# A softmax layer's batch loop written out, and four rearrangements in the stages around it

### Which function is being tuned?

```
x = x + ln(softmax_attention(ln(x), W_qkv, b_qkv, W_proj, b_proj))   # 16 heads of 16, causal
x = x + ln(ffn(ln(x), weight, disha))
x = x + ln(linear_attention_block(ln(x), ...))                       # 16 heads of 64, causal, then GELU MLP
x = x + ln(top2_of_8_experts(ln(x), Wg, W1, b1, W2, b2))             # capacity 1.05, then weighted sum
```

### Which lines change?

Five edits. (1) The softmax layer's hardware loop over turns 1 to 6 becomes a Python loop, so the turns are written out one after the other on all engines. (2) The head norm of batch 0 is computed in the constants block, ahead of the wait for the bias columns. (3) In the linear layer, the first scores of a group stand ahead of the last transposition of the group before and of the wait for the last three QK units; and the division of the last of a group's 16 chunks goes from ScalarE (four instructions) to VectorE (one). (4) In the expert stage, the load of the next weights is issued after the rows of the second row group, not the first. (5) x3 is written straight to the output tensor. In the combining stage seven of the 16 groups are added to it by an accumulating DMA from GpSimd, nine are added by VectorE and stored as before, and there are three sets of norm buffers in place of two.

```diff
+BY_TRANSFER = tuple(range(0, 13, 2))
+BY_VECTOR = tuple(g for g in range(N // P // 4) if g not in BY_TRANSFER)
...
-    x3_dram = nc.dram_tensor("x3_scratch", (N, D), F32).ap()
+    x3_dram = out_rows
...
+                dve.wait_ge(x_loaded, 16)
+                for j in range(TT):
+                    last = nc.vector.bn_stats(ln_h.stats[:, j, :], x_in[:, j, :])
+                chain_h.mark(last)
+                ln_h.sum_first(dve, 0, chain_h)
+                ln_h.sum_second(dve, 0, chain_h)
+                ln_h.sum_third(dve, 0, chain_h)
                 dve.wait_ge(load, 16 * (8 + 8 * HB))
...
+                    if h2 == 0:
+                        ln_h.power(pool, 0, 0)
+                        ln_h.wait_power(pool, 0, 0)
...
-            with eng.Fori(1, B - 1) as b:
+            for b in range(1, B - 1):
                 turn(b, GU_TURN, RU_TURN, True, True)
...
-                with sp.Fori(1, B - 2) as b:
+                for b in range(1, B - 2):
                     turn(b, GU_TURN, True, True, True)
...
+                    if j == G4 - 1:
+                        NUM.wait_evacuated(pe, g, NCH - 2)
                     NUM.wait_evacuated(pe, g, j * NG + NG - 1)
...
+                    G.wait_evacuated(pe, g, U["QK"] + NP + 3)
+                    score(g, 0)
                     if not first:
                         turn_last(g, g - 1, U)
 
                     for u in range(U["QK"] + NQK - R, U["QK"] + NQK):
                         G.wait_evacuated(pe, g, u)
-                    score(g, 0)
...
+                        if n == NCH - 1:
+                            den_chain.wait(dve, g)
+                            nc.vector.tensor_tensor(
+                                o[:, j % 2, g4 * 4 * DH1:(g4 + 1) * 4 * DH1].rearrange(
+                                    "p (h d) -> p h d", d=DH1),
+                                num[:, :, 0:DH1],
+                                den[:, n % 2, 1, :].rearrange("p (h a) -> p h a", a=1).broadcast_to(
+                                    [P, 4, DH1]), ALU.mult).then_inc(NUM.evacuated[NUM.slot(n)], 1)
...
-                        if q % NGR == 0 and (e2 == 0 or more):
+                        if q % NGR == 1 and (e2 == 0 or more):
...
-    LNS, LOADS = 2, 4
-    LAG = 1
+    LNS, LOADS = 3, 4
...
+                def add(g):
+                    pool.wait_ge(normed, g + 1)
+                    nc.gpsimd.dma_start(ov[g], flat(y[:, g, :, :]), accum_op=ALU.add).then_inc(added, 16)
+
                 for g in range(NG):
                     lns[g % LNS].power(pool, 0, g // LNS)
+                    if g - 1 in BY_TRANSFER:
+                        add(g - 1)
...
-                    if g >= LAG:
-                        finish(g - LAG)
-                for g in range(NG - LAG, NG):
-                    finish(g)
+                    if g - 1 in BY_VECTOR:
+                        finish(g - 1)
+                finish(NG - 1)
```

More of the change, by code:

```diff
@@ L156, in build @@
         sb("e_weights_place", [P, NW, HALF])
-        experts(nc, ident, rows_dram, raw, raw_loaded, W1, b1, W2, b2, sums_dram, x3_dram, held)
-        combine(nc, minus_half, sums_dram, x3_dram, held, out_rows)
+        x3_loaded = whole.enter_context(nc.semaphore("x3_loaded"))
+        experts(nc, ident, rows_dram, raw, raw_loaded, W1, b1, W2, b2, sums_dram, x3_dram, held, x3_loaded)
+        combine(nc, minus_half, sums_dram, x3_dram, held, x3_loaded, out_rows)
 def load_weights(sp, W1, W2, e, raw, raw_loaded):
@@ L358, in softmax_layer @@
         x_loaded = sem("a_x_loaded")
+        head_norm = sem("a_head_norm_applied")
+        chain_h = Chain(sem, "a_head_chain", 3)
+        ln_h = LayerNorm(nc, ctx, sem, "a_ln_head", TT, 1, minus_half, on_act=True)
         w_raw = x_res[:, :, :].rearrange("p j d -> p (j d)")[:, 0:CD * 2 * D].rearrange(
@@ L427, in _ @@
                     pool.wait_ge(made, 3 + h2)
+                    if h2 == 0:
+                        ln_h.power(pool, 0, 0)
+                        ln_h.wait_power(pool, 0, 0)
+            @block.scalar
+            def _(act):
+                ln_h.wait_power(act, 0, 0)
+                for j in range(TT):
+                    last = ln_h.apply(j, x_in[:, j, :], x_in[:, j, :])
+                    if j % 2 == 1:
+                        last.then_inc(head_norm, 1)
+                act.wait_ge(head_norm, TT // 2)
             @block.tensor
@@ L502, in softmax_layer @@
         split_hi, split_done = sem("a_split_high"), sem("a_split_done")
-        head_norm = sem("a_head_norm_applied")
         tail_norm = sem("a_second_norm_applied")
@@ L518, in cuts @@
             return k // NSEG * len(CUT) + CUT.index(k % NSEG) + 1
-        chain_h = Chain(sem, "a_head_chain", 3)
         chain_t = Chain(sem, "a_tail_chain", 3 * 3)
-        ln_h = LayerNorm(nc, ctx, sem, "a_ln_head", TT, 1, minus_half, on_act=True)
         ln_t = LayerNorm(nc, ctx, sem, "a_ln_tail", TT, 3, minus_half, on_act=True)
@@ L843, in before @@
                 def before():
-                    for i in range(4):
-                        head_apply(0, i)
                     for what in H_SEQ:
@@ L938, in before @@
                 def before():
-                    ln_h.power(pool, 0, 0)
                     for i in range(4):
@@ L1109, in before @@
                 def before():
-                    head_statistics(0, range(TT))
-                    summed(ln_h, 0, chain_h)
                     for i in range(4):
@@ L1755, in group @@
                             for n in range(2, NG):
-                                divide(g, (j + 1) * NG + n)
+                                if (j + 1) * NG + n < NCH - 1:
+                                    divide(g, (j + 1) * NG + n)
                     if not last_group:
@@ L2178, in _, with experts @@
                     locate(NGR - 1, step)
-def experts(nc, ident, rows_dram, raw, raw_loaded, W1, b1, W2, b2, sums_dram, x3_dram, held):
+def experts(nc, ident, rows_dram, raw, raw_loaded, W1, b1, W2, b2, sums_dram, x3_dram, held,
+            x3_held):
     MH = HE // P
@@ L2258, in experts @@
         y_gone = sem("e_y_gone")
-        x3_held = sem("e_x3_held")
         assert NQ % RING == 0
@@ L2337, in _ @@
                 xv = token_rows(x3_dram)
-                for g in range(HELD):
-                    sp.dma_start(held[:, g, :, :].rearrange("p j d -> p (j d)"), xv[g]
+                for k in range(HELD):
+                    sp.dma_start(held[:, k, :, :].rearrange("p j d -> p (j d)"), xv[BY_VECTOR[k]]
                                  ).then_inc(x3_held, 16)
@@ L2567, in _, with combine @@
                 turns(dve, turn)
-def combine(nc, minus_half, sums_dram, x3_dram, held, out_rows):
+def combine(nc, minus_half, sums_dram, x3_dram, held, x3_loaded, out_rows):
     NG = N // P // G4
-    LNS, LOADS = 2, 4
-    LAG = 1
+    LNS, LOADS = 3, 4
     with ExitStack() as ctx:
@@ L2582, in combine @@
         y = sb("f_y", [P, NG, G4, D])
-        x3 = sb("f_x3", [P, NG - HELD, G4, D])
+        x3 = sb("f_x3", [P, len(BY_VECTOR) - HELD, G4, D])
         y_loaded = [sem(f"f_y_loaded{i}") for i in range(LOADS)]
-        x3_loaded = [sem(f"f_x3_loaded{i}") for i in range(LNS)]
         normed = sem("f_normed")
@@ L2588, in combine @@
         stored = sem("f_stored")
+        added = sem("f_added")
         chain = Chain(sem, "f_dve_chain", 3 * NG)
-        lns = [LayerNorm(nc, ctx, sem, f"f_ln{i}", G4, NG // LNS, minus_half, on_act=True)
+        lns = [LayerNorm(nc, ctx, sem, f"f_ln{i}", G4, NG, minus_half, on_act=True)
                for i in range(LNS)]
@@ L2604, in _ @@
                     sp.dma_start(flat(y[:, g, :, :]), sv[g]).then_inc(y_loaded[g % LOADS], 16)
[L2605 to L2609, removed]
+                for k in range(HELD, len(BY_VECTOR)):
+                    sp.dma_start(flat(x3[:, k - HELD, :, :]), xv[BY_VECTOR[k]]).then_inc(x3_loaded, 16)
             @block.gpsimd
             def _(pool):
+                def add(g):
+                    pool.wait_ge(normed, g + 1)
+                    nc.gpsimd.dma_start(ov[g], flat(y[:, g, :, :]), accum_op=ALU.add).then_inc(added, 16)
                 for g in range(NG):
                     lns[g % LNS].power(pool, 0, g // LNS)
+                    if g - 1 in BY_TRANSFER:
+                        add(g - 1)
+                pool.wait_ge(added, 16 * len(BY_TRANSFER))
             @block.scalar
@@ L2618, in store @@
                 def store(g):
-                    act.wait_ge(out_ready, g + 1)
+                    act.wait_ge(out_ready, BY_VECTOR.index(g) + 1)
                     act.dma_start(ov[g], flat(y[:, g, :, :])).then_inc(stored, 16)
@@ L2627, in _ @@
                     last.then_inc(normed, 1)
-                    if g >= LAG:
-                        store(g - LAG)
-                for g in range(NG - LAG, NG):
-                    store(g)
-                act.wait_ge(stored, 16 * NG)
+                    if g - 1 in BY_VECTOR:
+                        store(g - 1)
```

(15 more changed lines are left out.)

### What did one profiled run look like?

One profiled execution on the slowest core, in us unless ns is written; L12 is line 12 of the kernel. 1 busy time (PEld: TensorE's weight loads), 2 busy tenths in 40 slices (PEclk: granted clock), 3 DMA queues, 4 the chain that ended last, 5 costly groups with the idle time before them and its releaser, 6 DMA issues. The chain is left out here.

```text
span 4468.1 us, 79789 instructions
## 1 busy us (share of the span) xinstructions
PE 4017.5 (90%) x27380; PEld 3085.7 (69%) x27380; DVE 2763.2 (62%) x8043; ACT 2138.8 (48%) x4071; POOL 1192.7 (27%) x1097
## 2 busy tenths in 40 slices
PE   4999999999996599999999999999999599999992
PEld 2444444434443488888888888888888499999992
DVE  4777877887882555555565556565565355656555
ACT  1565666666664445445454544445454233333333
POOL 3233343343332411111111111111111123333334
PEclk8898999999997799999999999999999799999996
DMA  3543433443430200000000000000000133333336
GB/s 69 90 92 63 82 87 63 82 89 61 73 77 20 76 15 25 16 25 25 24 20 17 16 20 17 15 19 19 19 18 30 33 73 65 65 62 72 61 65 213
DMA packets 177542, 231.47 MB, mean 52 GB/s; under 512 B 27404, under 2 KB 152683, under 8 KB 177120
## 3 DMA queue, kind: packets, MB, share of 16 engines
q1 hardware_dynamic: 149088, 189.53, 18.0%
q0 software_dynamic: 25728, 28.03, 4.1%
q10 hardware_dynamic: 2304, 8.39, 0.5%
HBM read 94.30 MB, written 87.05 MB: 41 GB/s over the span
## 5 line engine op out<-in xcount | busy, mean ns | idle before, releaser
L812 ACT ACTIVATE probs<-a_scores 128x1024 f32<-128x1024 f32 (+3 forms) x768 | 615.4, 812 | 371.7 <-PE a_scores L716 366.4
L973 DVE CUSTOM_DVE_ANT_0 a_scores<-a_scores,mask 128x384 f32<-128x384 f32 (+3 forms) x1024 | 481.5, 514 | 119.5 <-PE a_scores L702 113.7
L716 PEld LDWEIGHTS a_scores<-q_st,k_st 50*128 50x128 f32 x1536 | 150.5, 193 | 408.8 <-issue 277.1
L1706 ACT ACTIVATE l_o<-l_num,l_den 128x64 f32<-128x64 f32 x1024 | 238.5, 317 | 358.1 <-DVE l_den L2097 358.0
L269 POOL TENSOR_TENSOR l_ln_rstd<-l_ln_ve,minus_half 128x4 f32<-128x4 f32 x80 | 84.1, 1051 | 1143.7 <-DVE l_ln_ve L242 1143.5
L716 PE MATMUL a_scores<-q_st,k_st 50*128 50x512 f32 (+3 forms) x1536 | 353.0, 457 | 33.1 <-issue 25.3
L976 DVE TENSOR_REDUCE mx<-a_scores 128x2 f32<-128x1024 f32 x256 | 310.7, 1223 | 114.1 <-PE a_scores L702 112.3
L736 PE MATMUL a_out<-probs,v_aug 128*32 128x512 f32 (+3 forms) x3072 | 349.3, 529 | 1.9 <-POOL probs L905 1.8
L702 PE MATMUL a_scores<-k_st,q_st 48*128 48x512 f32 (+3 forms) x1536 | 308.9, 400 | 46.6 <-ACT probs L812 28.7
L905 POOL TENSOR_SCALAR_AFFINE_SELECT probs<-probs 128x512 f32<-128x512 f32 x256 | 163.2, 639 | 559.7 <-ACT probs L812 556.2
L2386 PE MATMUL e_out<-e_weights_hi,e_hT_hi 128*128 128x256 f32 x1088 | 303.9, 279 | 0.0
(11 more groups left out here) (266 smaller groups left out, 10525.4 us busy)
## 6 DMA issues: line engine op xcount, KB each, us to landing
q_st<-parts SPq DMA_DIRECT2D x192, 128.0 KB, 4.5
k_st<-parts SPq DMA_DIRECT2D x192, 128.0 KB, 6.2
expert_rows_scratch<-empty_row SPq DMA_DIRECT2D x34, 520.0 KB, 9.8
l_x<-x_scratch SPq DMA_DIRECT2D x32, 512.0 KB, 3.9
e_weights<-in_L_ffn_W_dram SPq DMA_DIRECT2D x16, 1024.0 KB, 7.2
e_rows<-expert_rows_scratch SPq DMA_DIRECT2D x24, 390.0 KB, 3.4
e_rows<-expert_rows_scratch SPq DMA_DIRECT2D x16, 520.0 KB, 4.6
x_in<-in_L_attn_x_dram SPq DMA_DIRECT2D x8, 1024.0 KB, 5.9
```

What stands on the lines that cost most here:

```text
L716: last = nc.tensor.matmul(psum_r[:, R.slot(u), h2, 0:w], k_st[rows, 2 * hg + pair, i * P:(i + 1) * P], q_st[rows, 2 * hg + pair, q0:q0 + w ...
L812: nc.scalar.activation(probs[:, k % 3, 2 * pair:2 * pair + 2, 0:w], psum_r[:, R.slot(u), :, 0:w], ACT.Exp).then_inc(R.evacuated[R.slot(u)], 1)
L973: last = nc.vector.tensor_tensor_reduce(s, s, mask[:, HALF - w:HALF], 1.0, LEAST, ALU.add, ALU.max, out[:, h2, :])
L1706: last = nc.scalar.activation(o[:, j % 2, head:head + DH1], psum_n[:, NUM.slot(n), h * DV:h * DV + DH1], ACT.Copy, scale=den[:, n % 2, 1, ...
```

### How long did it take before?

| what | before |
|---|---|
| time, median of 3 runs (lowest to highest) | 4475.75 us (4474.23 to 4476.74) |
| profiled execution: its time, its span | 4469.85 us, 4468.1 us |
| TensorE (PE) busy | 4017.5 us, 90% |
| VectorE (DVE) / ScalarE (ACT) / GpSimd (POOL) busy | 2763.2 / 2138.8 / 1192.7 us |
| PE idle before the score matmuls of L716, of it put down to "issue" | 33.1 us, 25.3 us |
| bias columns landed, which the constants block of the softmax layer waits for | 20.06 us after the start |
| batch 0: first statistics of the head norm, first transposition that uses it | 23.04 us, 30.91 us |
| last group of the combining stage: VectorE's add begins | 4463.81 us |

### Did it help?

New time over old: 0.9774, so faster.

The changed kernel took 4373.9 us (median of 4 runs, 4370.9 to 4377.44), the kernel before on the same chip 4474.99 us (4 runs, 4474.06 to 4476.74). The ratio is 0.9774, with a 95% interval of 0.9757 to 0.9791: 101 us less. The prediction said 4397 us, 4372 to 4435: the result lies inside, near the lower end.

A forecast was written before the change was run, and what follows sets the result against it. TensorE was taken to bound the softmax and linear layers (90% busy). Gains of 37 (loop) + 24 (linear layer) + 12 (combining) + 6 (head) = 79 us gave 4397 us, range 4372 to 4435.

The forecast's parts named there:

- the holes: Softmax layer: all engines fall idle together at five loop jumps, 25.3 us of issue idleness ahead of L716, counted as 25.
- the 37 forecast: Softmax layer's loop written out: 25 us of idleness at five jumps plus 12 us of half clock behind them.
- The clock behind the holes: Softmax layer: half clock for some ten us behind each of five jumps, counted as 2.5 us each, 12 us.
- The linear layer: Linear layer: PE's waits for ScalarE's last division (14 us gained) and last kT (13 us) shrink; 24 us counted.
- The combining stage: Combining stage: 16 groups gain 8 pairs x 1.5 = 12 us, after allowing for GpSimd's issue and DMA traffic.
- The experts: Expert stage: the edit moves nothing that PE waits for, so no term in the sum.
- The head: Start of the kernel: first transposition, at 30.91 us, could begin near 24, a gain of 6 us.
- The other side: Softmax turns: written-out code fetched over busy DMA queues stalls engines, 90 us lost, about 4524 us; chance of slower 0.05.

### Why was the prediction right, and where its steps missed?

The main cause of the measured outcome is the softmax layer's loop. At each of its five jumps TensorE stood for about 5 us with nothing shown that it waited for, and its matmuls ran slower behind it. With the turns written out this idleness, 25.3 us before, is zero, and it is 25.3 us again when the loop alone is put back into the changed kernel. On the chip of the result the score and value matmuls were also busy for 27.9 us less; the two make 53 of the 101 us. The next largest part is the linear layer with 28.4 us. The prediction gave 25 us to the holes: shown, by the trace and by taking the loop out and putting it in.

That the total came out well is in part luck. On the chip of the result the loop gave 53 us in place of the 37 forecast, the linear layer 28 in place of 24, the first batch's norm about 9 in place of 6, the experts 5 in place of nothing, and the combining stage 5 in place of 12. On two other chips the changed kernel took 86 and 84 us less than the kernel before, near the 79 forecast, but there the loop gave only 29 and 32 us; with the loop put back the kernel was still 57 and 52 us faster, so the other four edits together gave more than the loop.

The Trainium skill, page "Runtime: NRT & Kernel Launch", section "Instruction fetch mechanics", states that a taken branch to a page that the engine does not hold forces a transfer of that page before execution goes on. The trace fits: 5.02 us of idleness at the seam with the loop, and none where the turns are written out. The page of the profile also counts the packets of a queue of instruction transfers (q8): 252 in each of the four profiles in which TensorE jumps, 235 in each of the six in which it does not. That the idleness is spent on such a transfer was not measured.

**The clock behind the holes.** The prediction put 12 us on the matmuls that run at half clock behind each hole. On the chip of the result it was more: the same 6144 score and value matmuls were busy for 983.3 us instead of 1011.2, 28 us less. This is the term that was mis-sized there, and it makes 16 of the 22 us by which the gain of 101 us exceeds the forecast 79. But it is not a lasting gain. Undoing the loop in the changed kernel cost 28.7 and 31.8 us on two other chips, and the loop written out alone gained 38 on a third. Over its 25 us of holes the loop is thus worth 3 to 12 us of clock by the medians, at most what was predicted. The rest on the first chip was the course that the granted clock took: at full through all middle turns in that profile, at a half for 17 to 21 us at a time, with no jump near, in other profiles of the same code. Nor is that bound to the chip: one of five executions on another chip took 4369.96 us, the other four 4384.63 to 4391.61. Pauses of 4.6 us at the seams, without a jump, brought both the idleness (22.8 us) and the half clock back and cost 30.5 us over the written-out loop, so the fall needs no jump. Nor does it need a hole of that length: each of the six long falls in the middle of a written-out turn began within about 1 us behind TensorE's wait of 0.90 to 0.92 us for ScalarE's probabilities, which comes once in every turn. That this wait is the cause was not tried, and why the clock falls there in some turns and not in others is open.

**The linear layer.** Predicted 24 us, from two waits; the stage got 28.4 us shorter in the first trace and 27 to 30 in the others of the changed code. The scores that now run inside the wait for kT hid all of it (13.4 us to nothing). The division on VectorE did less than was said: the wait was to fall from 21.9 to a third and fell to 14.2 us; by the trace PE now waits for ScalarE's division, after the edit that of the chunk before. These two gave 21.1 us. A third wait, for kT (3.2 us), went too, nothing came back as waits further on, for which the prediction had held back 3 us, and about 4 us of the stage's gain were not followed to a wait.

**The combining stage.** Predicted 12 us, as 1.5 us for each pair of groups; measured 5.3. The step that failed is the size of the gain per pair. VectorE's own work for two groups is 5.67 us, near the 5.9 that were forecast, but two groups take 6.95 us in place of 7.94, 0.99 us less, as VectorE then stands for 1.28 us in each pair until ScalarE has applied the norm: a wait that the sum did not have. Eight pairs make 8 us, and about 1.7 us of it was lost at the first add of a loaded x3, which took 8.63 us in place of 6.95 with a wait of 2.98 us for the last loads of x3; the last 1 us was not followed. So the DMA traffic that the prediction held an allowance for is the smaller part of the shortfall, although an accumulating transfer took 2.2 times the DMA time of a plain store per MB. This is read from the traces and was not tried apart.

**The experts.** The prediction said that the later load of weights moved nothing that PE waits for. It did: PE's waits for expert rows fell from 30.3 to 22.7 us, the second from 8.8 to 1.3 (30.3 and 22.7 less the longest, 21.5 and 21.4), as the rows of the second group are now issued ahead of the 2 MB of weights and no longer behind them; the stage got 4.9 us shorter. The prediction's step failed by putting this at nothing.

**The head.** Computing the first batch's norm earlier was predicted to give 6 us. The first transposition came 6.1 us earlier, the first matmul that needs the maxima 9.0 us.

**The other side.** The prediction's rival was that the longer code stalls every engine, at a price of 90 us. This did not come: no issue idleness of the kind was left before the score matmuls in any kernel whose loop was written out on all engines.

### What carries over to other kernels?

Look for short stretches in which the engines are idle at once and the profile names no releaser: in a loop on all engines they can be the jumps, and their price can be read off (here five times 5 us, plus the matmuls that run at half clock behind each). Writing the loop out on one engine need not pay: here neither TensorE alone nor all engines but TensorE gained anything, as the engine that kept its jump kept the whole hole. Read the granted clock of several executions before giving microseconds to it, as its course moved the same kernel by more than 15 us; and when a chain is shortened on one engine, ask which wait comes next: in the combining stage it was 1.28 us for ScalarE in every pair of groups.

### What did the runs show of the hardware?

Jumps of different engines at one seam did not add up: with PE's jump alone the holes were 25.0 us in sum, with all engines' 25.3, and with all but PE's 24.5. In the last case VectorE showed 23.7 us of idleness with no releaser, ScalarE none and GpSimd 1.5.

The granted clock fell to a half behind a short wait: with the loop written out alone, TensorE waited 0.90 us for ScalarE at 460 us, was busy for 7.09 of 8 us at 0.75 in that window, then for the whole 16 us from 464 to 480 at 0.50, and was back at 0.97 in the next window. The same turns of the changed kernel, with the same wait, ran at 1.00 throughout in its first profile. The Trainium skill, page "TensorE: Matmul & The Clock Gate", Part 1, states that the throttled clock is the default which activity releases, and that the number of slow matmuls differs from run to run of one kernel. The runs agree with the second: the changed kernel's score and value matmuls were busy for 983.3, 1008.8 and 1003.6 us in its three profiles.
